# Projecting the first group with f32 weights, and splitting the weights later with ScalarE sums and TensorE unit products

### What does this kernel compute?

```python
x = x + LN(attn(LN(x)));  x = x + LN(mx_linear(x))     # x is (8, 2048, 512), f32
def attn(x):                                            # 16 heads of 32
    q = l2norm(silu(conv4(x @ Wq))) / sqrt(32); k = l2norm(silu(conv4(x @ Wk)))
    v = silu(conv4(x @ Wv));  gate = x @ Wg;  beta = sigmoid(x @ Wb)
    for t in range(T):                                  # a 32x32 state S for each head
        S = S + outer(k[t], (v[t] - k[t] @ S) * beta[t]);  o[t] = q[t] @ S
    return (o * rsqrt(mean(o*o) + 1e-5) * nw * silu(gate)) @ Wo
```

### Which lines change?

Group 0's projections multiply the unscaled f32 weights with an f32 copy of x (`xt_first`), with unscaled taps. For the weights' scale ScalarE sums magnitudes by row; one transpose, one maximum and one product for all five weights give the power of two, in slots 5 to 8 of body 0. In slots 12 to 23 ScalarE writes the high halves, and TensorE makes each low piece in PSUM (W times a scaled unit matrix, less the high half), which ScalarE moves to f16. Only group 1 and later use the halves. The first row sums of Wo move from body 0 to body 1, and the scaled taps get a tile of their own. The diff, cut to its core:

```diff
         w_stage = {n: late_rows[:, 2 * i:2 * i + 2].rearrange("p a n -> p (a n)") for i, n in enumerate("kqvg")}
-        w_stage["b"] = square[:].rearrange("p q c t -> p (q c t)")[:, 0:D]
+        xt_first = w_f[:, 0:2].rearrange("p a n -> p (a n)").rearrange("p (c t) -> p c t", c=Q4)
+        w_stage["b"] = w_f[:, 2]
         w_max = sb("w_max", [len(split_order)])
-        w_part = sb("w_part", [4, Q4])
...
+        rest_ps = (chain_ps, state_ps, o_ps)
...
+        def taps_of(group):
+
+            return conv_w if group == 0 else taps[:]
...
-        SPREAD_AT = (0, 2)
+        init_pool_steps = len(filled) + 3 + 2 * H4
+        w_pieces = [(name, kc) for name in split_order for kc in range(1 if name == "b" else Q4)]
+        pieces_at = {12: "k", 13: "qb", 19: "v", 23: "g"}
+
+        def pieces_to(name):
+
+            return 1 + max(n for n, piece in enumerate(w_pieces) if piece[0] == name)
+
+        TURN_MAX_AT = (1, 2)
+        SPREAD_AT = (2, 1)
...
-            def spread_max(batch):
-
-                names = batches[batch]
-                pe.wait_ge(max_made, batch + 1)
...
+            def turn_max():
+
+                pe.wait_ge(max_made, len(split_order))
+                pe.transpose(chain_ps[0:len(split_order), 0:P], w_max[:], ident[:]).then_inc(max_turned, 1)
+
+            def spread_max():
+                n = len(split_order)
+                pe.wait_ge(top_made, 1)
+                pe.matmul(chain_ps[:, P:P + n], ones_row[0:n], w_diag[0:n], start=True, stop=True).then_inc(top_spread, 1)
...
+            def first_times_x(dst, name, cols, full):
+
+                staged = w_stage[name].rearrange("p (c n) -> p c n", c=Q4)
+                for kc in range(Q4):
+                    if name == "b":
+                        pe.wait_ge(wb_placed, 1)
+                    else:
+                        pe.wait_ge(loaded[name][kc], 16)
+                    last = pe.matmul(dst, staged[:, kc, cols], xt_first[:, kc], start=(kc == 0), stop=(kc == Q4 - 1))
+                    if kc < Q4 - 1:
+                        yield
+                if full:
+                    last.then_inc(full.sem, 1)
...
+            def rest_of(name):
+
+                pe.wait_ge(hi_made[name], 1)
+                for n, (of, kc) in enumerate(w_pieces):
+                    if of != name:
+                        continue
+                    w = split_order.index(name)
+                    src = w_stage["b"] if name == "b" else w_stage[name].rearrange("p (c n) -> p c n", c=Q4)[:, kc]
+                    hi = w_hi[name][:].rearrange("p c n -> p (c n)") if name == "b" else w_hi[name][:, kc]
+                    dst = rest_ps[n % 3]
+                    if n >= 3:
+                        pe.wait_ge(lo_made, n - 2)
+                    pe.matmul(dst[:], w_unit[:, w], src, start=True, stop=False)
+                    pe.matmul(dst[:], minus_ident16[:], hi, start=False, stop=True).then_inc(rest_full, 1)
...
-                split_ready(name)
+                col = P * (2 * half + part)
                 if name == "k" and half == 0 and part == 0:
                     pe.wait_ge(xlo_made.sem, xlo_made.after(g, 2))
-                col = P * (2 * half + part)
+                if g == 0:
+                    pe.wait_ge(xt_made.sem, xt_made.after(g, 2))
+                    yield from first_times_x(b[:, G * part:G * part + G], name, slice(col, col + P), full if part == 1 else None)
+                    return
+                split_ready(name)
                 yield from times_x(g, b[:, G * part:G * part + G], name, slice(col, col + P), full if part == 1 else None)
...
+                if i == 1:
+                    pe.wait_ge(lo_made, len(w_pieces))
                 for c in range(NC):
                     for n, step in enumerate((read_state, solve, update)):
                         if "back" in stages:
                             step(g1, c)
+                        if i == 0:
+                            for name in pieces_at.get(3 * c + n, ""):
+                                rest_of(name)
+                        if i == 0 and (c, n) == TURN_MAX_AT:
+                            turn_max()
                         if i == 0 and (c, n) == SPREAD_AT:
-                            spread_max(2)
+                            spread_max()
...
-            for batch in range(2):
-                spread_max(batch)
...
+            def sum_weight(name):
+
+                n = split_order.index(name)
+                if name == "b":
+                    act.wait_ge(wb_placed, 1)
+                else:
+                    for kc in range(Q4):
+                        act.wait_ge(loaded[name][kc], 16)
+                act.activation(w_lo[name][:].rearrange("p c n -> p (c n)"), w_stage[name], ACT.Abs,
+                               accum_out=w_max[:, n:n + 1]).then_inc(max_made, 1)
+
             def split_high(name):
+
                 n = split_order.index(name)
-                act.wait_ge(power_made, 1 + next(i for i, names in enumerate(batches) if name in names))
+                act.wait_ge(power_made, 1)
+                act.activation(w_unit[:, n], ident[:], ACT.Copy, scale=inv_power[:, n:n + 1])
                 act.activation(w_hi[name][:].rearrange("p c n -> p (c n)"), w_stage[name], ACT.Copy,
                                scale=inv_power[:, n:n + 1]).then_inc(hi_made[name], 1)
-                if name in "vg":
-
-                    act.wait_ge(hi_made[name], 1)
-                    act.activation(w_stage[name], w_stage[name], ACT.Copy, scale=inv_power[:, n:n + 1]).then_inc(hi_made[name], 1)
+
+            def split_low(name):
+
+                for n, (of, kc) in enumerate(w_pieces):
+                    if of == name:
+                        act.wait_ge(rest_full, n + 1)
+                        lo = w_lo[name][:].rearrange("p c n -> p (c n)") if name == "b" else w_lo[name][:, kc]
+                        act.activation(lo, rest_ps[n % 3][:], ACT.Copy).then_inc(lo_made, 1)
+
+            def move_first_x():
+                for kcs in (slice(0, 2), slice(2, 4)):
+                    act.wait_ge(xt_full.sem, xt_full.after(0, 1))
+                    act.activation(xt_first[:, kcs, 0:P], bank[bank_no["x0"]][:].rearrange("p (c t) -> p c t", c=Q4)[:, kcs],
+                                   ACT.Copy).then_inc(xt_made.sem, 1)
...
-                act.wait_ge(scales_ready, t + 1)
+                if g == 0:
+                    act.wait_ge(params_loaded, 16)
+                else:
+                    act.wait_ge(scales_ready, 1)
...
-            for n in range(NT):
-                move_x(0, n)
-            for name in "kqb":
-                split_high(name)
+            move_first_x()
+            for name in "kqv":
+                sum_weight(name)
...
-                    if i == 0 and n in (2, 6):
-                        split_high("v" if n == 2 else "g")
+                    if i == 0 and n in (1, 2):
+                        sum_weight({1: "g", 2: "b"}[n])
+                    if i == 0:
+                        for name in pieces_at.get(n, ""):
+                            split_high(name)
+                            split_low(name)
...
-            def split_low(name):
-
-                n = split_order.index(name)
-                hi, lo = (w[name][:].rearrange("p c n -> p (c n)") for w in (w_hi, w_lo))
-                dve.wait_ge(hi_made[name], 1)
-                return dve.scalar_tensor_tensor(lo, w_stage[name], inv_power[:, n:n + 1], hi, ALU.mult, ALU.subtract)
-
-            def find_powers(batch):
-
-                names = batches[batch]
-                first, m = split_order.index(names[0]), len(names)
-                for name in names:
-                    n = split_order.index(name)
-                    if name == "b":
-                        dve.wait_ge(wb_placed, 1)
-                        last = dve.tensor_reduce(w_max[:, n:n + 1], w_stage["b"], AX_X, ALU.max, apply_absolute_value=True)
-                        continue
-                    k = "kqvg".index(name)
-                    for kc in range(Q4):
-                        dve.wait_ge(loaded[name][kc], 16)
-                        last = dve.tensor_reduce(w_part[:, k, kc:kc + 1], w_stage[name][:, D * kc:D * kc + D], AX_X, ALU.max,
-                                                 apply_absolute_value=True)
-                    last.then_inc(part_made, 1)
-                    dve.wait_ge(part_made, k + 1)
-                    last = dve.tensor_reduce(w_max[:, n:n + 1], w_part[:, k], AX_X, ALU.max)
-                last.then_inc(max_made, 1)
-                dve.wait_ge(max_turned, batch + 1)
-                dve.tensor_reduce(w_top[0:1, 0:m], chain_ps[0:1, P:P + P * m].rearrange("p (m k) -> p m k", m=m), AX_X, ALU.max)\
-                   .then_inc(top_made, 1)
-                dve.wait_ge(top_spread, batch + 1)
-                p, done = power[:, first:first + m], 2 * batch
```

(120 more changed lines are left out.)

2 lines of the change are left out of this document (removed).

### Where does the old version spend its time?

How to read it: one execution, slowest core, us unless ns; L and a number is a source line. 1 busy time by engine, 2 the same in 40 slices (tenths; PEclk the granted TensorE clock), 3 DMA queues, 4 the chain that set the end, 5 groups by cost and what they waited for, 6 DMA issues and landing times.

```text
span 646.8 us, 32852 instructions; the slowest of 8 cores (640.8 to 646.8 us)
## 1 busy us (share of the span) xinstructions
PE 532.6 (82%) x14475; PEld 385.9 (60%) x14475; DVE 531.7 (82%) x1278; ACT 307.3 (48%) x891; POOL 292.9 (45%) x411
## 2 busy tenths in 40 slices
PE   1276448978788798899999998999899989869995
PEld 0154326856575677658765776577657875545532
DVE  1687998989899879989898989898989889955643
ACT  2147332753365538643774367436743583323421
POOL 4003624161956344653656275527562555273241
PEclk9999768979799899899999999999999999959998
DMA  6700010011000200001200020002000100020001
GB/s 176 250 2 1 2 33 3 4 49 58 2 4 4 69 4 4 4 4 37 68 4 5 19 85 5 3 19 86 5 4 20 53 5 4 20 84 4 20 34 49
DMA packets 10324, 21.05 MB, mean 33 GB/s; under 512 B 963, under 2 KB 963, under 8 KB 10182
## 3 DMA queue, kind: packets, MB, share of 16 engines
q1 hardware_dynamic: 10182, 18.95, 9.0%
HBM read 14.75 MB, written 4.19 MB: 29 GB/s over the span
## 4 chain that ended last, share of the span: by engine, by line
PE 55%; DVE 23%; issue 11%; ACT 7%; POOL 2%; DMA 1%; SPq 0%; POOLq 0%; ACTq 0%; DVEq 0%
PE bank L510 8%; PE bank L601 8%; PE bank L512 7%; PE bank L511 7%; PE chain_ps L555 6%; DVE inv L1136 5%; DVE outer L1132 5%; PE bank L621 5%; PE o_ps L555 4%; DVE acc L1045 4%; PE bank L545 4%; PE state_ps L555 3%; ACT grid_q L836 2%; PE chain_ps L565 2%; DVE w_part L993 1%
## 5 line engine op out<-in xcount | busy, mean ns | idle before, releaser
L1045 DVE SCALAR_TENSOR_TENSOR acc<-bank,params,acc 128x255 f32<-128x255 f32 (+2 forms) x288 | 118.6, 468 | 0.0
L1136 DVE TENSOR_TENSOR inv<-inv,outer 128x30 f32<-128x30 f32 (+14 forms) x240 | 88.3, 368 | 8.0
L1132 DVE TENSOR_TENSOR outer<-inv 128x30 f32<-128x30 f32 (+14 forms) x240 | 88.6, 369 | 6.8
L759 ACT ACTIVATE u_sb<-chain_ps 128x128 f32<-128x128 f32 x64 | 17.9, 280 | 111.4 <-PE chain_ps L555 111.2
L601 PE MATMUL bank<-w_o,o_gated 128*128 128x512 f32 x128 | 66.7, 638 | 1.7 <-issue 1.3
L621 PE MATMUL bank<-w_f,late_rows 128*128 128x512 f32 x128 | 64.8, 631 | 0.0
L1491 POOL TENSOR_TENSOR o_rstd<-o_var,minus_half 128x16 f32<-128x16 f32 x16 | 46.5, 2918 | 19.9 <-DVE o_var L1158 19.8
L755 ACT ACTIVATE rhs<-chain_ps 128x128 f32<-128x128 f32 x64 | 17.6, 276 | 70.3 <-PE chain_ps L555 70.2
L724 ACT ACTIVATE acc<-bank,params 128x256 f32<-128x256 f32 x96 | 49.2, 572 | 0.0
L836 ACT ACTIVATE grid_q<-z_q,inv_scale 128x32 fp8e4<-128x32 f32 x224 | 48.9, 316 | 0.0
L1463 POOL TENSOR_TENSOR kv_tok<-v_tok,k_norm 128x1024 f32<-128x1024 f32 x8 | 15.3, 1912 | 73.8 <-issue 73.8
(11 more groups left out here) (183 smaller groups left out, 1496.1 us busy)
## 6 DMA issues: line engine op xcount, KB each, us to landing
x_in<-in_x_dram SPq DMA_DIRECT2D x8, 512.0 KB, 4.1
late_rows<-in_x_dram SPq DMA_DIRECT2D x7, 512.0 KB, 5.0
out_dram<-late_rows SPq DMA_DIRECT2D x12, 256.0 KB, 2.2
late_rows<-in_L_attn_Wk_dram SPq DMA_DIRECT2D x4, 256.0 KB, 5.7
late_rows<-in_L_attn_Wq_dram SPq DMA_DIRECT2D x4, 256.0 KB, 8.4
late_rows<-in_L_attn_Wv_dram SPq DMA_DIRECT2D x4, 256.0 KB, 8.2
late_rows<-in_L_attn_Wg_dram SPq DMA_DIRECT2D x4, 256.0 KB, 8.9
z_q<-in_L_ffn_weight_dram SPq DMA_DIRECT2D x2, 512.0 KB, 7.4
```

The lines of the kernel that those rows point to most:

```text
L1045: dve.scalar_tensor_tensor(a[:, m, lag:], b[:, m, 0:G - lag], conv_w[:, t, 2 * half + m, j:j + 1], a[:, m, lag:], ALU.mult, ALU.add).then_ ...
L1132: dve.tensor_tensor(o, inv[:, j + 1:, j:j + 1].broadcast_to([P, n, j]), inv[:, j:j + 1, 0:j].broadcast_to([P, n, j]), ALU.mult).then_inc(s ...
L1136: dve.tensor_tensor(inv[:, j + 1:, 0:j], inv[:, j + 1:, 0:j], o, ALU.add).then_inc(s.sem, 1)
```

### How fast was the old version?

| | before |
|---|---|
| time, median of 3 runs | 651.03 us (650.09 to 651.1) |
| the profiled execution's own time | 648.64 us |
| its span, slowest core | 646.8 us (all cores 640.8 to 646.8) |
| TensorE busy | 532.6 us, 82% |
| VectorE busy | 531.7 us, 82% |
| ScalarE busy | 307.3 us, 48% |
| GpSimd busy | 292.9 us, 45% |
| mean granted TensorE clock | 0.942 to 0.955 by core |

### Faster or slower?

The kernel now needs 1.1% less time.

| | before | changed |
|---|---|---|
| time, median of 4 runs | 651.07 us (650.09 to 652.0) | 643.37 us (640.65 to 643.71) |
| the profiled execution's own time, and span | 648.64 us, 646.8 us | 643.09 us, 640.8 us |
| TensorE, VectorE busy in the profile | 532.6, 531.7 us | 555.3, 511.4 us |
| ScalarE, GpSimd busy | 307.3, 292.9 us | 322.1, 286.4 us |
| mean granted TensorE clock by core | 0.942 to 0.955 | 0.953 to 0.970 |

The ratio is 0.9889, 95% interval 0.9868 to 0.991: 7.7 us faster.

What follows compares the result with a forecast made beforehand. It took one serial start, not any engine's throughput, to bound the first 107 us. Removing 14 + 5 us, less 3 for sums and 3 for splits, gave 13 us faster: 638 us, range 631 to 647.

Steps and rivals of the forecast that it cites:

- two terms of the sum: Group 0's inverse begins about 16 us earlier; the splits behind it give 3 us back.
- The serial start is the bound, and its removal comes through: First 107 us: one serial start binds, not any engine's throughput; group 0's inverse should begin about 16 us earlier.
- 19 us leave the chain and ScalarE's sums give 3 back: Before group 0's inverse: 14 us from 16.6 to 30.94 and 5 us at 39.89 go; 3 us of sums are exposed.
- the scans of two weights: VectorE's scans of v and g from 39.89 us, twice 2.38 us, leave the chain: 5 us.
- the 0.49 us that had been worked out from eight transposes: Group 0's projections: a 256-column f32 matmul costs about 0.49 us, replacing three f16 ones, so they get no dearer.
- The splits behind it cost 3 us: Beside the elimination: ScalarE's 18 us and TensorE's 24 us of splits give back only 3 us, through group g and lockstep.
- The strongest way to slower: Lockstep splits outrun the elimination and sums wait for late weights; over 16 us back, near 655 us; slower has chance 0.09.
- The first half: Splits run past the elimination and hold up the turn of x and group 1's k projection.
- The second: At the start, ScalarE's sums wait for late weights; with the splits, over 16 us given back.

### Why was the prediction right in direction and wrong in its terms?

The forecast was 638 us, 13 us faster; measured 643.37 us, 7.7 us faster, ratio 0.9889 (0.9868 to 0.991). Direction and range held, the range in part by luck: two terms of the sum were off in opposite directions (21.7 us gained in front instead of 16, 14 us given back behind instead of 3), and the clock, which was not in the sum, took the whole gain away when the kernel was measured again. The main cause of the small gain is the split of the weights, which now ends after the inverse that the recurrence had been waiting for.

- *The serial start is the bound, and its removal comes through.* Right. The first projection moved from 30.94 to 17.20 us, and the inverse of group 0, which the next body needs, begins at 50.8 instead of 72.5 us.
- *19 us leave the chain and ScalarE's sums give 3 back.* Too small: 21.7 us were gained. The sums give nothing back, as TensorE's f32 projections run without a gap from 17.20 to 34.8 us and hide them: with sums over 128 columns instead of 2048 the inverse began at 50.4 us, as without that edit. Of the gain 13.7 us lie before the first projection and 8 us behind it, where 5 had been counted for the scans of two weights; after those scans the maxima also had to be turned and spread (44.9 to 46.3 us before), and then TensorE, nearly idle from 42 to 46 us, took mostly 0.21 us for an f16 product until 50.3 us (granted clock 0.59 from 46 to 50 us) and 0.11 after. An f32 product of 256 columns cost two passes of 0.244 us in the mean, the 0.49 us that had been worked out from eight transposes. That agreement is luck in part: those transposes ran at the start at 0.24 us each, four later ones in the changed kernel took 0.67 us together, and the f32 passes themselves went from 0.48 us (16 to 20 us) to some 0.22 us.
- *The splits behind it cost 3 us.* This is the step that failed, and the main cause of the small gain: they cost about 14 us. The inverse's last step starts at 83.9 us, 22.5 us earlier than before, and the first solve, the recurrence's first use of the inverse, at 98.6, 8.4 us earlier. The prediction added up busy times (18 us of ScalarE, 24 us of TensorE) and set them beside the making of the inverse (72.5 to 106.9 us before). But the splits are one alternating chain: it begins only behind a silu of v's convolution, at 48.6 us, each weight starts with a high half of 1.9 us, for which TensorE waits in all but g, each piece takes two f32 passes and an f16 product, and v and g wait for the turn of x, a projection and a gate. It ends at 93.4 us, 9 us after the inverse. The other 5 us are the state read and the projections of body 1's first slot, which before ran ahead of the late inverse (from 99.7 to 107.0) and now stand behind the splits (93.5 to 98.6).
- *What shows it.* Without the products and evictions that make the low halves the kernel took 634.07 us (0.9787, 0.9727 to 0.9847), with the first solve at 85.4 us, right at the inverse; at a like clock its cores were 13 to 15 us faster. With an f16 product in place of each f32 unit product it took 638.06 us (0.9823, 0.9791 to 0.9855), and the recurrence began 5 to 7.5 us earlier, about half of the tail. With all low halves on VectorE the inverse itself came 8.5 us later and the solve at 98.5, so that is no cure. The kernel before had left v and g to GpSimd, at 4.1 us each, and no run tries that beside the new front.
- *The strongest way to slower: splits past the elimination and sums waiting for weights.* The first half is what happened, at 14 us and not over 16. The second didn't: the sums cost nothing.
- *Not foreseen: the clock.* The same kernel measured again took 650.95 us against 649.95 before (1.0019, 0.9993 to 1.0046). Most of its cores were granted 0.81 from between 25 and 30 us until about 200 us (a mean under 0.935 over the span) and had spans 9 us longer than the others in that session (645.7 against 637.0 us). The kernel before stood under a mean of 0.935 in 2 of 112 core spans of that session. With the projections held back by 12 us, until Wo's load had landed, 30 of 32 spans were above 0.935 again, at a price of 4 to 7 us in the time. So in some sessions the early, dense start brings the fall of the clock, by itself or through the loads that still run beside it, and the gain of 7.7 us holds only where the clock stays up. The splits make this worse: being on TensorE, they stretch with its clock, and the recurrence starts at 101.5 us on a core whose clock fell and at 90.7 on one whose clock did not, while without the low pieces it starts at 80.1 and 80.0.

The Trainium skill, "TensorE: Matmul & The Clock Gate", Part 1, describes a peak-current limiter that takes a die to 13/16 of the clock under dense matmuls. That is 0.8125, and the 0.81 of the traces agrees. By the page the whole die goes; here cores 4 and 5 stood at 0.962 and cores 6 and 7, of the same die, at 0.92, so the measurement decides for pairs of cores.

Open: why the clock of no core fell in the first measurement (all 32 spans at 0.953 or more) and that of most did later, and why the kernels without the f32 unit products also take some 5 us less from the first to the last solve (497 to 498 against 501 to 505 us on cores above 0.935; the kernel before has 498 and 503 on two of its cores). Neither was tried.

### What carries over to other kernels?

When work is moved beside a long elimination, add it up as a chain, with its first possible start, its hand-overs and what else stands in order on the engines, and not as busy time; the deadline is the first instruction of the next stage that needs it. A gain at the start of an eight-core kernel that comes from filling TensorE has to be measured in more than one session, with the granted clock of each core beside it. Not tried, but worth a run: to place the last piece of such a split by its consumer, as g's low half is first read at 122.8 us, yet the recurrence of the next body waits at its top for all pieces, whose PSUM banks are its own; and to use an engine with room, as GpSimd had.

### What did the hardware show that was not expected?

- Two cores of one die differ in granted clock from the next two in the same execution: 0.962 and 0.963 on cores 4 and 5, 0.922 and 0.924 on 6 and 7.
- An f16 product of 256 columns took 0.21 us when the kernel before began its projections, at 31 us, and 0.11 us later. From 30 to 34 us its matmuls lasted 416 ns in the mean, from 38 to 42 us 273 ns, with a granted clock of 1.00 in both windows; TensorE had been busy 1.23 of the 7 us before 31. The granted clock alone doesn't say at which of the two levels (1.2 and 2.4 GHz) the engine runs just after a quiet stretch. The f32 projections of the changed kernel show it too: 654 ns in the mean from 16 to 20 us, 379 ns from 24 us on.
